# Graph network kernel: the edge network's GpSimd work given to VectorE and ScalarE, and the sum's two parts turned by TensorE

## Chip, cores and metric

The kernel runs on one core of one Trainium2 chip. The metric is the device time of one execution in microseconds, as the median of several runs. A core has TensorE (matrix multiplies, "PE" in the rows), VectorE ("DVE"), ScalarE ("ACT"), GpSimd ("POOL") and SyncE ("SP", which here only issues DMA transfers). Each engine works through its own instructions in order and waits on semaphores for the others.

## The reference

Four graph layers follow each other, each with a residual and a layer norm, on 3125 nodes of 64 features and 53125 edges. The change lies in the second layer:

```python
def _L1_gnn_ref(x, edge_index, edge_attr, W1, b1, W2, b2, W3, b3, W4, b4):
    row, col = (edge_index[0], edge_index[1])
    h = jnp.concatenate([x[row], edge_attr], axis=1)
    h = jax.nn.relu(h @ W1 + b1)          # 128 wide, one row per edge
    h = h @ W2 + b2
    agg = scatter_mean(h, col, x.shape[0])
    g = jnp.concatenate([x, agg], axis=1)
    g = jax.nn.relu(g @ W3 + b3)
    return g @ W4 + b4
x = _layernorm(x + _L1_gnn_ref(x, edge_index, edge_attr_32, ...), axis=-1)
```

## The kernel before

Nodes are in 25 tiles of 125. Edges are sorted into 25 blocks d by the tile of their target; a block has 26 sub-tiles j of 128 edge slots. Gathering and scattering are matrix multiplies with one-hot matrices. The second layer's edge network goes block by block, and each block in seven groups g: six of four sub-tiles (512 columns of 128 hidden features each), and one of two (256 columns). So it has 175 steps, `step = 7 * d + g`. Every engine has this step loop written out with its own offsets; the order of work on an engine is the order of the loop body. One step does:

- TensorE (L3022, "px"): gathers the source nodes' projection with the one-hot of the source, in three bf16 pieces, 12 matmuls (6 for the narrow group), into one of four PSUM banks.
- VectorE (L3216, "add"): adds the edges' own part from e1_in and writes `pre`, of which there are three.
- ScalarE (L3144, "relu"): writes the ReLU, rounded to fp32r, as the first half of `act_two`, of which there are four.
- The remainder ("rest"), exact ReLU minus rounded ReLU, is the second half of `act_two`. For g in 1, 3, 5 VectorE makes it from `pre` (L3199). For g in 0, 2, 4, 6 ScalarE writes the exact ReLU into `whole` (L3150) and GpSimd subtracts (L3109).
- The one-hots of the target come from memory in bf16 and are copied to fp32r `hot_e`, of which there are four: by GpSimd for five groups of a block (L3099), by ScalarE for g in 1, 5 (L3153).
- TensorE (L3035, "sum"), three steps later: 4 matmuls (2 for the narrow group) add both halves to a PSUM bank, 256 columns wide. The whole block adds up there.

After a block, in step g = 4 of the next one, VectorE adds the bank's two 128-column parts into `both` (L3234); TensorE transposes `both` in g = 5, after that step's px and sum (L3043, "turn"); VectorE scales it into `agg` in g = 6 (L3242, "agg"). The one-hot of the next block's sources is made by VectorE in g = 1 (L3193, "src").

In TensorE's body a step is px(step), sum(step - 3), turn, then the chunk's parts. In VectorE's it is add(step), rest(step - 1), src, and then the rest:

```python
for step in range(E_STEPS):
    ...
    pe.wait_ge(sem("e1_added"), step - 3)      # TensorE: px(step) overwrites the bank of step - 4
    ...
    dve.wait_ge(sem("px_got"), step + 1)       # VectorE: add(step)
```

Every four tiles (a chunk c) the node network W3, W4, the layer norm and the tables of the third layer are woven in, at fixed offsets from `hid_step(c) = 7 * (last tile + 1) + 7`: HID (L3053, L3054, four matmul records, waits for agg) at +0, OUT (L3062) at +3, EVICT and the norm's head on VectorE at +4 to +7 (L3256, L854 to L861), its end at +11 (L928, L929), TURN (L3071) at +13, HUP (L3080) at +17, LEFT on VectorE (L3270, L3271) at +21, LOW (L3275) at +25. The pattern repeats every four blocks; below, block b0 is the one in whose g = 0 HID lies, and b1, b2, b3 follow.

Of the kernel before, what the change touches and what calls it, by code (L numbers as in the profile page):

```python
# [7 lines left out]
F32 = mybir.dt.float32  # L8
# [6 lines left out]
AX = mybir.AxisListType.X  # L15
# [133 lines left out]
def build(nc, I, out):  # L149
# [23 lines left out]
    with ExitStack() as ctx:  # L173
# [134 lines left out]
        whole = [y1[:, (13 + 4 * k) * HID:(17 + 4 * k) * HID] for k in range(2)]  # L308
        both = [y1[0:NP_, (11 + k) * HID:(12 + k) * HID] for k in range(2)]
# [2513 lines left out]
        REST_BY_POOL = (0, 2, 4, 6)  # L2823
        CAST_BY_ACT = (1, 5)
# [50 lines left out]
        def sp_edge2(sp):  # L2875
            sp.wait_ge(sem("deg_stored"), 16)
            sp.wait_ge(sem("e1_made"), 8 * (NT - 1) + 7)
            for half in range(2):
                sp.wait_ge(sem(f"e1_stored{half}"), 16 * NT)
                sp.wait_ge(sem(f"ids_stored{half}"), 16 * (NT // 2 + 1 - half))  # L2880
                sp.wait_ge(sem(f"hot_stored{half}"), 16 * (NT // 2 + 1 - half))
            sp.dma_start(xt_rows[C:C + 1, :], deg_out[1].rearrange("i p -> (i p)").unsqueeze(0))\
                .then_inc(sem("deg_back"), 16)
            for d in range(NT):
                if d >= 2:
                    sp.wait_ge(sem("src_hot"), d - 1)
                sp.dma_start(src_row[d % 2], row_of_ids(d, 1)).then_inc(sem(f"ids_back{d % 2}"), 16)
                if d == 0:
                    sp.wait_ge(sem("z_mm"), 3 * NT)
                if d >= 2:  # L2890
                    sp.wait_ge(sem("hot_pool"), casts_e(7 * (d - 1) - 1, False))
                    sp.wait_ge(sem("hot_act"), casts_e(7 * (d - 1) - 1, True))
                sp.dma_start(hot_in[d % 2].rearrange("p j n -> p (j n)"), hot_out[d])\
                    .then_inc(sem(f"hot_back{d % 2}"), 16)
                if d >= 2:
                    sp.wait_ge(sem("e1_added"), 7 * (d - 1))
                sp.dma_start(e1_in[d % 2], e1_out[d]).then_inc(sem(f"e1_in{d % 2}"), 16)
                for c in range(NCH):
                    if d == (0 if c < 2 else 4 * c - 2):
                        if c >= 2:  # L2900
                            sp.wait_ge(sem("agg_read"), CH * (c - 1))
                        sp.dma_start(rcp_row[c % 2][:, 0:chunk(c) * NP_],
                                     deg_out[0, c * CH:c * CH + chunk(c), :].rearrange("i p -> (i p)")
                                     .partition_broadcast(128)).then_inc(sem(f"rcp_in{c % 2}"), 16)
            sp.wait_ge(sem("src_hot"), NT)
            sp.dma_start(row_s, row_of_ids(0, 1)).then_inc(sem("ids_back0"), 16)
            sp.dma_start(row_d, row_of_ids(0, 0)).then_inc(sem("ids_back0"), 16)

        def rests(s, pool):

            return sum((k % 7 in REST_BY_POOL) == pool for k in range(s + 1))

        def casts_e(s, act):

            return sum((k % 7 in CAST_BY_ACT) == act for k in range(s + 1))

        def wait_rest(engine, s):

            pool = s % 7 in REST_BY_POOL
            engine.wait_ge(sem("rest_pool" if pool else "rest_dve"), rests(s, pool))  # L2920

        def wait_hot_e(engine, s):

            act = s % 7 in CAST_BY_ACT
            engine.wait_ge(sem("hot_act" if act else "hot_pool"), casts_e(s, act))
# [75 lines left out]
        def pe_edge2(pe):  # L3001
# [11 lines left out]
            for step in range(E_STEPS):  # L3013
# [12 lines left out]
                if LAG <= step < G7 + LAG:  # L3026
# [4 lines left out]
                    wait_hot_e(pe, s)  # L3031
                    pe.wait_ge(sem("act_relued"), s + 1)
                    wait_rest(pe, s)
# [6 lines left out]
                if at == 0 and 1 <= d <= NT:  # L3040
                    d -= 1
                    pe.wait_ge(sem("both_added"), d + 1)
                    nc.tensor.transpose(bank(4 + d % 2, NP_, 2 * HID), both[d % 2], ident[0:NP_, 0:NP_])\  # L3043
# [48 lines left out]
        def cast_hot(engine, op, s, name):  # L3092

            d, g = divmod(s, 7)
            js = groups(d)[g]
            engine.wait_ge(sem(f"hot_back{d % 2}"), hot_landed(d, 0))
            if s >= NE:
                engine.wait_ge(sem("act_summed"), s - NE + 1)
            op(hot_e[s % NE][:, 0:len(js), :], hot_in[d % 2][:, js[0]:js[0] + len(js), :]).then_inc(sem(name), 1)  # L3099

        def pool_edge2(pool):
            for s in range(G7 + 1):
                if s < G7 and s % 7 not in CAST_BY_ACT:
                    cast_hot(pool, nc.gpsimd.tensor_copy, s, "hot_pool")
                r = s - 1
                if r >= 0 and r % 7 in REST_BY_POOL:
                    n = len(groups(r // 7)[r % 7])
                    pool.wait_ge(sem("act_relued"), r + 1)
                    nc.gpsimd.tensor_tensor(act_two[r % 4][:, 0:n, 1, :],  # L3109
                                            whole[rests(r, True) % 2][:, 0:n * HID].rearrange("p (k h) -> p k h", h=HID),  # L3110
                                            act_two[r % 4][:, 0:n, 0, :].bitcast(F32), ALU.subtract)\
                        .then_inc(sem("rest_pool"), 1)

# [7 lines left out]
        def act_edge2(act):  # L3121
# [15 lines left out]
            for step in range(E_STEPS):  # L3137
                if step < G7:
# [7 lines left out]
                    if g in REST_BY_POOL:  # L3146
                        n = rests(step, True)
                        if n > 2:
                            act.wait_ge(sem("rest_pool"), n - 2)
                        ins = A(whole[n % 2][:, 0:m], pre[step % 3][:, 0:m], ACT.Relu)  # L3150
                    ins.then_inc(sem("act_relued"), 1)
                    if g in CAST_BY_ACT:
                        cast_hot(act, lambda to, of: A(to, of, ACT.Copy), step, "hot_act")  # L3153
# [20 lines left out]
        def dve_edge2(dve, chain):  # L3174
# [21 lines left out]
            def rest(s):  # L3196
# [5 lines left out]
                    .then_inc(sem("rest_dve"), 1)  # L3202

            src_tables(0)
            for step in range(E_STEPS):
                if step < G7:
# [5 lines left out]
                    if step >= 3:  # L3212
                        dve.wait_ge(sem("act_relued"), step - 2)
                        if (step - 3) % 7 not in REST_BY_POOL:
                            wait_rest(dve, step - 3)
                    V.tensor_tensor(pre[step % 3][:, 0:m], bank(step % 4, m),  # L3216
                                    e1_in[d % 2][:, 4 * g * HID:4 * g * HID + m], ALU.add).then_inc(sem("e1_added"), 1)
                if 1 <= step <= G7 and (step - 1) % 7 not in REST_BY_POOL:
                    rest(step - 1)
# [7 lines left out]
                d, at = divmod(step - LAG - 1, 7)  # L3227
                if at == 0 and 1 <= d <= NT:
                    d -= 1
                    dve.wait_ge(sem("act_summed"), 7 * d + 7)  # L3230
                    if d >= 2:
                        dve.wait_ge(sem("sum_turned"), d - 1)
                    got = bank(4 + d % 2, 2 * HID)[0:NP_, :]
                    V.tensor_reduce(both[d % 2], got.rearrange("p (t h) -> p h t", t=2), AX, ALU.add).then_inc(sem("both_added"), 1)  # L3234
# [11 lines left out]
                if step == G7 + 4:  # L3246
                    dve.wait_ge(sem("rest_pool"), rests(G7 - 1, True))
# [263 lines left out]
        def dve_attention(dve, chain):  # L3511
            dve.wait_ge(sem("act_summed"), G7)
            dve.wait_ge(sem("hot_pool"), casts_e(G7 - 1, False))
            dve.wait_ge(sem("hot_act"), casts_e(G7 - 1, True))
# [375 lines left out]
        def pool_fast(pool):  # L3890
            pool_records(pool, 1)
            pool_edge2(pool)
# [149 lines left out]
```

## Time and profile before

| what | value |
|---|---|
| median of 3 runs | 1653.72 us (1652.78 to 1654.42) |
| the profiled execution's own time | 1656.8 us |
| its span, first to last instruction | 1655.0 us |
| mean granted TensorE clock | 0.857 of full speed |
| edge network's steps, first px to last block's turn | 766.7 to 1049.7 us from the span's start |
| busy over the span: TensorE, VectorE, ScalarE, GpSimd | 76%, 65%, 49%, 40% |

The profile is of one execution; its times are microseconds from the span's start. "Idle before" in a row is the engine's idle time ahead of the instruction and what ended it. Two neighbouring instructions of an engine overlap a little, so the distance of their starts is shorter than the duration of the first.

### The profile page before, as it was taken

The numbers are of one execution on the slowest core, as the hardware profiler recorded it, in microseconds if no ns is written. First come the engines' busy times: TensorE is split into PE (matmuls) and PEld (weight loads), VectorE is DVE, ScalarE is ACT, GpSimd is POOL, SyncE is SP. The second block draws the span as 40 slices with busy tenths as digits, with TensorE's granted clock in tenths as the row PEclk, the third lists the DMA queues.
The fourth block names the chain that finished last, engine by engine and source line by source line (L and its number), as shares of the span: only waits on it lengthen the run. The fifth ranks groups of instructions, "written<-read, shape, count | busy, mean of one in ns | idle before, by whom it ended". The sixth has DMA issues, their size and how long they took to land.

```text
span 1655.0 us, 46737 instructions
## 1 busy us (share of the span) xinstructions
PE 1256.5 (76%) x19204; PEld 1134.4 (69%) x19205; DVE 1072.6 (65%) x2449; ACT 814.5 (49%) x2162; POOL 669.5 (40%) x733
## 2 busy tenths in 40 slices
PE   5764452626263689997988888789999989989896
PEld 2653342525252568996878777679999988889896
DVE  8333332425252543467878888688888878978886
ACT  5053442525252532115766666456666657555554
POOL 2777777777777700003878777200100100000000
PEclk9566665767666689997999999899999997999998
DMA  6935555747474858355878778466666503445442
GB/s 193 367 120 206 201 203 187 258 170 276 154 291 139 297 222 289 141 221 224 346 295 314 301 296 314 166 252 236 241 228 233 209 27 138 167 165 193 153 176 81
DMA packets 86125, 359.59 MB, mean 217 GB/s; under 512 B 23740, under 2 KB 35281, under 8 KB 78929
## 3 DMA queue, kind: packets, MB, share of 16 engines
q1 hardware_dynamic: 72594, 348.83, 57.2%
q0 software_dynamic: 13312, 7.69, 1.8%
q8 instruction: 155, 2.54, 0.6%
q14 instruction: 64, 0.52, 0.1%
HBM read 250.77 MB, written 105.68 MB: 215 GB/s over the span
## 4 chain that ended last, share of the span: by engine, by line
PE 35%; POOL 30%; DVE 15%; issue 14%; ACT 4%; DMA 1%; POOLq 0%; DVEq 0%; SPq 0%; ACTq 0%
POOL recs L2192 25%; PE ps L3706 8%; PE ps L2664 6%; PE ps L3352 6%; POOL rounded L3109 4%; PE ps L3720 3%; PE ps L3022 3%; PE ps L3035 2%; POOL rounded L3099 2%; DVE arena L3294 1%; DVE arena L3295 1%; PE ps L3408 1%; ACT arena L3424 1%; PE ps L3337 1%; DVE arena L673 1%
## 5 line engine op out<-in xcount | busy, mean ns | idle before, releaser
L2192 POOL DMA_INDIRECT recs<-arena x416 | 414.0, 995 | 160.3 <-issue 126.0
L2514 PE MATMUL ps<-ident,arena 128*128 128x128 f32 (+1 forms) x175 | 47.5, 419 | 240.6 <-DVE arena L2381 182.3
L2375 DVE TENSOR_TENSOR arena<-arena 128x25 f32<-128x25 int32 x25 | 5.0, 199 | 310.5 <-DMA arena<-recs 274.0
L2514 PEld LDWEIGHTS ps<-ident,arena 128*128 128x128 f32 (+1 forms) x175 | 32.4, 212 | 248.9 <-issue 242.6
L3706 PE MATMUL ps<-arena 125*128 125x64 bf16 x5850 | 192.2, 194 | 11.1 <-issue 10.9
L3706 PEld LDWEIGHTS ps<-arena 125*128 125x128 bf16 x5850 | 186.3, 98 | 13.8 <-issue 13.6
L3752 ACT ACTIVATE arena<-ps,arena 128x64 f32<-128x64 f32 x650 | 141.6, 334 | 102.8 <-PE ps L3720 102.6
L3099 POOL CAST rounded<-arena 128x512 fp32r<-128x512 bf16 (+1 forms) x125 | 95.1, 778 | 167.3 <-DMA arena<-hot_out 163.1
L3109 POOL TENSOR_TENSOR rounded<-y,rounded 128x512 fp32r<-128x512 f32 x100 | 130.2, 1302 | 75.9 <-ACT y L3150 75.8
L3144 ACT ACTIVATE rounded<-arena 128x512 fp32r<-128x512 f32 (+1 forms) x175 | 104.7, 598 | 98.2 <-DVE arena L3216 97.3
L3022 PE MATMUL ps<-arena 125*128 125x128 bf16 x1950 | 145.9, 227 | 4.2 <-DVE arena L3193 4.2
L3035 PE MATMUL ps<-rounded 128*128 128x256 f32 x650 | 124.2, 312 | 30.5 <-POOL rounded L3109 29.9
L3216 DVE TENSOR_TENSOR arena<-ps,arena 128x512 f32<-128x512 f32 (+1 forms) x175 | 112.5, 648 | 38.7 <-PE ps L3022 36.5
L3352 PE MATMUL ps<-arena,y 128*68 128x125 f32 x984 | 123.0, 276 | 10.3 <-ACT y L3434 5.0
L3022 PEld LDWEIGHTS ps<-arena 125*128 125x128 bf16 x1950 | 121.2, 103 | 13.6 <-issue 7.2
L2664 PE MATMUL ps<-agg,arena 125*128 125x193 bf16 (+1 forms) x1250 | 124.6, 253 | 5.3 <-DVE yn L2682 4.9
L2547 ACT ACTIVATE arena<-arena 128x832 f32<-128x832 f32 x25 | 22.4, 898 | 197.1 <-DMA arena<-recs 197.0
L3035 PEld LDWEIGHTS ps<-rounded 128*128 128x128 f32 x650 | 92.4, 198 | 36.0 <-issue 35.6
L3352 PEld LDWEIGHTS ps<-arena,y 128*68 128x68 f32 x984 | 107.2, 143 | 13.5 <-issue 13.1
L2664 PEld LDWEIGHTS ps<-agg,arena 125*128 125x128 bf16 x1250 | 107.6, 101 | 11.4 <-issue 9.9
L2584 ACT ACTIVATE arena<-ps 128x512 f32<-128x512 f32 (+1 forms) x192 | 83.8, 522 | 41.9 <-PE ps L2539 41.9
L2403 DVE TENSOR_TENSOR arena<-iota,iota_i 128x768 bf16<-128x768 bf16 (+1 forms) x150 | 99.8, 735 | 0.9
(392 smaller groups left out, 2717.8 us busy)
## 6 DMA issues: line engine op xcount, KB each, us to landing
arena<-ids_out SPq DMA_DIRECT2D x100, 832.0 KB, 6.4
arena<-hot_out SPq DMA_DIRECT2D x75, 832.0 KB, 4.8
arena<-e_out SPq DMA_DIRECT2D x25, 1664.0 KB, 8.6
arena<-adj_out SPq DMA_DIRECT2D x41, 800.0 KB, 7.9
e_out<-arena SPq DMA_DIRECT2D x25, 1024.0 KB
hot_out<-arena SPq DMA_DIRECT2D x25, 832.0 KB
adj_out<-arena SPq DMA_DIRECT2D x25, 800.0 KB
e_out<-arena SPq DMA_DIRECT2D x25, 640.0 KB
```

Of the source, the lines that this page charges most:

```text
L2192: nc.gpsimd.indirect_dma_start(out=recs, out_offset=bass.IndirectOffsetOnAxis(ap=slot_row[:, t:t + 1], axis=0), in_=rec_in[:, t, :], in_of ...
L2403: ins = V.tensor_tensor(to[d % 2][:, a:b, :].rearrange("p j (n t) -> p j n t", t=2), steps, twice[d % 2][:, kind, a:b, :].unsqueeze(2).to_ ...
L2664: ins = M(to, blocks[0:NP_, k, :], yp[l % 2][:, k, 0:PIECES * C + (l == 0)], start=k == 0, stop=k == NT - 1, skip_group_check=True)
L3022: ins = M(bank(step % 4, HID, k * HID), src_hot[d % 2][0:NP_, j * SLOTS:(j + 1) * SLOTS], px[:, block_of(d, j), piece, :], start=piece == ...
L3035: ins = M(bank(4 + d % 2, 2 * HID), hot_e[s % NE][:, k, :], act_two[s % 4][:, k, :, :].rearrange("p t h -> p (t h)"), start=j == 0, stop=j ...
L3099: op(hot_e[s % NE][:, 0:len(js), :], hot_in[d % 2][:, js[0]:js[0] + len(js), :]).then_inc(sem(name), 1)
L3109: nc.gpsimd.tensor_tensor(act_two[r % 4][:, 0:n, 1, :], whole[rests(r, True) % 2][:, 0:n * HID].rearrange("p (k h) -> p k h", h=HID), act_ ...
L3144: ins = A(act_two[step % 4][:, 0:m // HID, 0, :], pre[step % 3][:, 0:m].rearrange("p (k h) -> p k h", h=HID), ACT.Relu)
L3216: V.tensor_tensor(pre[step % 3][:, 0:m], bank(step % 4, m), e1_in[d % 2][:, 4 * g * HID:4 * g * HID + m], ALU.add).then_inc(sem("e1_added" ...
L3352: ins = M(bank(6 + d % 2, NP_)[0:ROW, :], xmsg[n % 3][:, k, :], hot32[(7 * d + j // 4) % NH][:, j % 4, 0:NP_], start=j == 0, stop=j == NT, ...
L3706: ins = M(bank(step % 4, C, k * C), hot_r[d % 2][r][0:NP_, j * SLOTS:(j + 1) * SLOTS], px3[:, block_of(d, j), piece, r * C:(r + 1) * C], s ...
L3752: ins = A(xrel[q % 3][:, 0, k, :], bank(q % 4, C, k * C), ACT.Copy, scale=w_all[:, d, j:j + 1])
```

## The change

GpSimd leaves the edge network. VectorE makes all seven remainders of a block. ScalarE copies all seven groups of one-hots, right behind each relu, and no longer writes `whole`. The sum's two parts are no longer added by VectorE: ScalarE copies the whole 256-column bank into `both` (now 256 wide) in g = 4, and TensorE turns both halves with two fp32 matmuls against the identity, which add up in PSUM. All waits on GpSimd's semaphores become waits on ScalarE's or VectorE's.

```diff
-        both = [y1[0:NP_, (11 + k) * HID:(12 + k) * HID] for k in range(2)]
+        both = [y1[0:NP_, (8 + 2 * k) * HID + 512:(10 + 2 * k) * HID + 512] for k in range(2)]
 # SyncE, before the load of hot_in
-                    sp.wait_ge(sem("hot_pool"), casts_e(7 * (d - 1) - 1, False))
-                    sp.wait_ge(sem("hot_act"), casts_e(7 * (d - 1) - 1, True))
+                    sp.wait_ge(sem("hot_act"), 7 * (d - 1))
 # TensorE
-                    wait_hot_e(pe, s)
+                    pe.wait_ge(sem("hot_act"), s + 1)
                     pe.wait_ge(sem("act_relued"), s + 1)
-                    wait_rest(pe, s)
+                    pe.wait_ge(sem("act_rest"), s + 1)
...
-                    nc.tensor.transpose(bank(4 + d % 2, NP_, 2 * HID), both[d % 2], ident[0:NP_, 0:NP_])\
+                    to = bank(4 + d % 2, NP_, 2 * HID)
+                    M(to, both[d % 2][:, 0:HID], ident[0:NP_, 0:NP_], start=True, stop=False)
+                    M(to, both[d % 2][:, HID:2 * HID], ident[0:NP_, 0:NP_], start=False, stop=True)\
                         .then_inc(sem("sum_turned"), 1)
 # GpSimd: pool_edge2 (all its casts and subtractions) is gone
-            pool_edge2(pool)
 # ScalarE
-                    if g in REST_BY_POOL:
-                        n = rests(step, True)
-                        if n > 2:
-                            act.wait_ge(sem("rest_pool"), n - 2)
-                        ins = A(whole[n % 2][:, 0:m], pre[step % 3][:, 0:m], ACT.Relu)
                     ins.then_inc(sem("act_relued"), 1)
-                    if g in CAST_BY_ACT:
-                        cast_hot(act, lambda to, of: A(to, of, ACT.Copy), step, "hot_act")
+                    if g == 0:
+                        act.wait_ge(sem(f"hot_back{d % 2}"), hot_landed(d, 0))
+                    js = groups(d)[g]
+                    A(hot_e[step % NE][:, 0:len(js), :], hot_in[d % 2][:, js[0]:js[0] + len(js), :], ACT.Copy)\
+                        .then_inc(sem("hot_act"), 1)
+                d, at = divmod(step - LAG - 1, 7)
+                if at == 0 and 1 <= d <= NT:
+                    d -= 1
+                    act.wait_ge(sem("act_summed"), 7 * d + 7)
+                    if d >= 2:
+                        act.wait_ge(sem("sum_turned"), d - 1)
+                    A(both[d % 2], bank(4 + d % 2, 2 * HID)[0:NP_, :], ACT.Copy).then_inc(sem("both_added"), 1)
 # VectorE
-                if 1 <= step <= G7 and (step - 1) % 7 not in REST_BY_POOL:
+                if 1 <= step <= G7:
                     rest(step - 1)
...
-                    V.tensor_reduce(both[d % 2], got.rearrange("p (t h) -> p h t", t=2), AX, ALU.add).then_inc(sem("both_added"), 1)
```

## Rows read from the trace of the kernel before

**Rows 1.** The page: the chain that ended last, by line.
```profile
POOL recs L2192 25%; PE ps L3706 8%; PE ps L2664 6%; PE ps L3352 6%; POOL rounded L3109 4%; PE ps L3720 3%; PE ps L3022 3%; PE ps L3035 2%; POOL rounded L3099 2%; DVE arena L3294 1%; DVE arena L3295 1%; PE ps L3408 1%; ACT arena L3424 1%; PE ps L3337 1%; DVE arena L673 1%
```

**Rows 2.** Busy time by window: PE, PEld, DVE, ACT, POOL, clock, DMA share, GB/s.
```profile
956.79:1001.96 45.17, 38.30 (x445) 34.30 (x445) 39.30 (x65) 29.63 (x57) 34.30 (x37) 1.00 0.81 309
```

**Rows 3.** Groups by shape, 911.42 to 1001.96 (eight blocks), VectorE and GpSimd: busy, mean.
```profile
L3199 DVE SCALAR_TENSOR_TENSOR rounded<-arena,rounded 128x512 fp32r<-128x512 f32 x24 | 22.7, 947 | 1.7 <-ACT rounded L3144 1.5
...
L3109 POOL TENSOR_TENSOR rounded<-y,rounded 128x512 fp32r<-128x512 f32 x24 | 34.8, 1451 | 16.2 <-ACT y L3150 16.2
```

**Rows 4.** Timeline of VectorE in a plain block: start, duration, instruction.
```profile
792.90 0.69 DVE L3216 TENSOR_TENSOR arena<-ps,arena 128x512 f32<-128x512 f32 x1
...
795.69 0.69 DVE L3216 TENSOR_TENSOR arena<-ps,arena 128x512 f32<-128x512 f32 x1 [0.42 <-PE ps L3022]
...
799.12 0.69 DVE L3199 SCALAR_TENSOR_TENSOR rounded<-arena,rounded 128x512 fp32r<-128x512 f32 x1
799.73 0.28 DVE L3242 TENSOR_TENSOR agg<-ps,arena 128x125 f32<-128x125 f32 x1
...
801.01 0.69 DVE L3216 TENSOR_TENSOR arena<-ps,arena 128x512 f32<-128x512 f32 x1 [0.41 <-PE ps L3022]
...
802.61 0.69 DVE L3216 TENSOR_TENSOR arena<-ps,arena 128x512 f32<-128x512 f32 x1
```

**Rows 5.** Timeline of TensorE in the same block, the turn and the next px.
```profile
797.88 0.33 PE L3043 MATMUL ps<-ident,y 125*128 125x125 f32 x1
798.04 0.50 PE L3022 MATMUL ps<-arena 125*128 125x128 bf16 x6
```

**Rows 6.** Timeline of ScalarE: a relu, a cast, a PSUM copy.
```profile
796.41 0.63 ACT L3144 ACTIVATE rounded<-arena 128x512 fp32r<-128x512 f32 x1 [0.48 <-DVE arena L3216]
...
990.12 0.61 ACT L3153 ACTIVATE rounded<-arena 128x512 fp32r<-128x512 bf16 x1
990.64 0.40 ACT L3169 ACTIVATE arena<-ps 125x296 bf16<-125x296 f32 x1
```

**Rows 7.** The chain in order of time: eight fp32 matmuls of 125 columns, 16 records.
```profile
1186.24 1.76 PE ps L3352 x16
```

**Rows 8.** Timeline of VectorE and TensorE: src of blocks 1, 4, 5, 6, 7, 23; turns.
```profile
782.54 1.53 DVE L3193 TENSOR_SCALAR arena<-arena,pidx_f 128x3328 bf16<-128x3328 f16 x1
...
811.31 1.08 DVE L3193 TENSOR_SCALAR arena<-arena,pidx_f 128x3328 bf16<-128x3328 f16 x1
...
817.27 0.33 PE L3043 MATMUL ps<-ident,y 125*128 125x125 f32 x1
...
822.72 1.51 DVE L3193 TENSOR_SCALAR arena<-arena,pidx_f 128x3328 bf16<-128x3328 f16 x1
834.28 1.08 DVE L3193 TENSOR_SCALAR arena<-arena,pidx_f 128x3328 bf16<-128x3328 f16 x1
...
846.64 1.08 DVE L3193 TENSOR_SCALAR arena<-arena,pidx_f 128x3328 bf16<-128x3328 f16 x1
...
1027.78 1.08 DVE L3193 TENSOR_SCALAR arena<-arena,pidx_f 128x3328 bf16<-128x3328 f16 x1
...
1034.29 0.33 PE L3043 MATMUL ps<-ident,y 125*128 125x125 f32 x1 [0.19 <-DVE y L3234]
...
1043.30 0.33 PE L3043 MATMUL ps<-ident,y 125*128 125x125 f32 x1
```

**Rows 9.** Timeline: parts of the chunk work on VectorE and TensorE.
```profile
1050.44 0.42 DVE L854 TENSOR_REDUCE stat<-yn 125x4 f32<-125x256 f32 x1
1050.89 0.17 DVE L855 TENSOR_SCALAR stat<-stat 125x4 f32<-125x4 f32 x1
...
991.74 0.46 DVE L3271 TENSOR_TENSOR arena<-ps,arena 125x296 f32<-125x296 f32 x1
...
979.26 0.62 PE L3071 MATMUL ps<-ident,xn 125*64 125x125 f32 x4 [0.48 <-DVE xn L929]
```

**Rows 10.** Timeline of TensorE: a long wait for GpSimd and the sum after it.
```profile
836.63 1.19 PE L3035 MATMUL ps<-rounded 128*128 128x256 f32 x4 [3.01 <-POOL rounded L3109]
```

**Rows 11.** Waits of TensorE, 911.42 to 1001.96: total, times, longest.
```profile
PE ps L3035 <- POOL rounded L3109: 10.1, 9, 3.0
```

More of the change, by code:

```diff
@@ L307, in build @@
         pre.append(e2_at([128, 4 * HID]))
-        whole = [y1[:, (13 + 4 * k) * HID:(17 + 4 * k) * HID] for k in range(2)]
-        both = [y1[0:NP_, (11 + k) * HID:(12 + k) * HID] for k in range(2)]
+        both = [y1[0:NP_, (8 + 2 * k) * HID + 512:(10 + 2 * k) * HID + 512] for k in range(2)]
         ln1_sq = y1[0:NP_, 0:13 * C].rearrange("p (i f) -> p i f", f=C)
@@ L2822, in build @@
         TURN_SUM = 2
-        REST_BY_POOL = (0, 2, 4, 6)
-        CAST_BY_ACT = (1, 5)
         def hi(ap):
@@ L2907, in sp_edge2 @@
             sp.dma_start(row_d, row_of_ids(0, 0)).then_inc(sem("ids_back0"), 16)
[L2909 to L2925, printed above, removed]
         def hid_step(c):
@@ L3090, in dve_split @@
                 V.tensor_tensor(low(at), left(c), mid(at), ALU.subtract).then_inc(sem("tab_low"), 1)
[L3092 to L3112, printed above, removed]
         def act_watt(act):
@@ L3201, in rest @@
                                        in1=act_two[s % 4][:, 0:n, 0, :].bitcast(F32), op0=ALU.max, op1=ALU.subtract)\
-                    .then_inc(sem("rest_dve"), 1)
+                    .then_inc(sem("act_rest"), 1)
             src_tables(0)
@@ L3213, in dve_edge2 @@
                         dve.wait_ge(sem("act_relued"), step - 2)
-                        if (step - 3) % 7 not in REST_BY_POOL:
-                            wait_rest(dve, step - 3)
+                        dve.wait_ge(sem("act_rest"), step - 2)
                     V.tensor_tensor(pre[step % 3][:, 0:m], bank(step % 4, m),
                                     e1_in[d % 2][:, 4 * g * HID:4 * g * HID + m], ALU.add).then_inc(sem("e1_added"), 1)
-                if 1 <= step <= G7 and (step - 1) % 7 not in REST_BY_POOL:
+                if 1 <= step <= G7:
                     rest(step - 1)
@@ L3226, in dve_edge2 @@
                         .then_inc(sem("x_b4"), 1)
[L3227 to L3233, printed above, removed]
-                    V.tensor_reduce(both[d % 2], got.rearrange("p (t h) -> p h t", t=2), AX, ALU.add).then_inc(sem("both_added"), 1)
                 d, at = divmod(step - LAG - TURN_SUM - 1, 7)
@@ L3246, in dve_edge2 @@
                 if step == G7 + 4:
-                    dve.wait_ge(sem("rest_pool"), rests(G7 - 1, True))
                     for k in range(2):
@@ L3512, in dve_attention @@
             dve.wait_ge(sem("act_summed"), G7)
-            dve.wait_ge(sem("hot_pool"), casts_e(G7 - 1, False))
-            dve.wait_ge(sem("hot_act"), casts_e(G7 - 1, True))
+            dve.wait_ge(sem("hot_act"), G7)
             def message(d, q):
```

## Prediction

> **What bounds the kernel now.** I read the page first, for the chain that ended last: the edge network shows in it through GpSimd (L3109, L3099) as much as through TensorE (L3022, L3035) [rows 1]. So GpSimd's subtraction sits on the path, and the question is what sits there without it. The windows come next: in four blocks, 45.17 us, VectorE is busy 39.30 us, TensorE 38.30, GpSimd 34.30, ScalarE 29.63 [rows 2]. No engine is full; the stage is bound by how they wait for each other. The waits name the worst: TensorE waits 10.1 us in eight blocks for GpSimd's remainder [rows 11]. Then the timelines, to follow one block around.
>
> A plain block (no chunk work) takes 9.71 us, add(g=2) to the next block's add(g=2), 792.90 to 802.61. The ring closes through four points: add2 at 792.90, add4 at 795.69 (2.79 us), the turn at 797.88 (2.19), the next block's add1 at 801.01 (3.13), its add2 at 802.61 (1.60) [rows 4, 5]. Behind the turn TensorE has no gap: px6, sum3, px0, sum4, px1, and add1 waits 0.41 us for that px1. So whatever lengthens the turn, or brings it later, lengthens the block.
>
> **Prices.** VectorE: an add or a clean remainder of 512 columns lasts 0.69 us, and the next instruction starts 0.61 us after it (799.12 to 799.73) [rows 4]. Before, remainders last 0.947 us in the mean [rows 3]. With GpSimd idle I take all as clean, 0.61 us from start to start. The bounds are 0.61 and 0.87 (0.947 less the same 0.08 of overlap). No 256-column remainder is in the trace; I take 0.34 us, between nothing and 0.61. src costs 0.99 (1.60 less the add's 0.61), agg 0.20 (0.28 less 0.08) [rows 4].
>
> The trace stretches an operation with two SBUF inputs (L3199) from 0.69 to 0.947 us [rows 3, 4]. The Trainium skill (SBUF — State Buffer, "Who interferes with whom") says that a VectorE instruction with two SBUF inputs shares a read interface with a GpSimd instruction that reads SBUF. The trace agrees with that; by it the stretch goes with GpSimd, and by a stretch of other origin the block would be longer, as in the third rival.
>
> ScalarE: add to relu 0.72 us (795.69 to 796.41), a cast to the next 0.52, a relu to the next 0.53 (0.63 less the same overlap), a PSUM copy of 296 columns 0.40 [rows 4, 6]. That last is my value for the copy of 256 columns into `both`; its bounds are 0 and 0.40.
>
> TensorE: the turn is one record today and holds the next px off by 0.16 us [rows 5]. Two fp32 matmuls of 125 columns are four records; eight such matmuls run as 16 records in 1.76 us, 0.11 each [rows 7], so 0.44 plus some wider weights, 0.48 us. The bounds are 0.16 (as a transpose) and 0.64 (four times 0.16). It adds 0.32 us.
>
> **A plain block after.** Remainders of g = 0, 2, 4, 6 move to VectorE, each queued behind the next step's add.
> - add2 to add4: add2, rest1, add3, rest2, four times 0.61 = 2.44. Before it was 2.79, since the two pieces that stood there were a stretched remainder and a wait of 0.42 for a px held up by GpSimd's rest0. rest0 is now done before src, so this wait goes.
> - add4 to turn: 0.72 + 0.53 + 0.52 + 0.40 + 0.07 for the signal = 2.24, against 2.19. The reduction on VectorE is gone, but the copy stands on ScalarE behind relu4 and the new cast4.
> - turn to the next add1: 3.13 + 0.32 = 3.45.
> - add1 to add2: now add1, rest0, src: 1.60 + 0.61 = 2.21.
> The sum is 10.34 us, 0.63 slower than 9.71. VectorE's own work is 12 x 0.61 + 2 x 0.34 + 0.99 + 0.20 = 9.19, so it idles some 1.1 us a block, at add6 and at add1, waiting for px behind the late turn. In halves: src to turn 0.99 + 2.44 + 2.24 = 5.67, turn to src 3.45 + 1.22 = 4.67.
>
> **Blocks with chunk work.** Into b0: HID lies behind the turn. Before, turn to src is 822.72 - 817.27 = 5.45 [rows 8]; plus 0.32 plus 0.61 is 6.38, and with 5.67 the block takes 12.05. b0 to b1: EVICT and the head of the norm add 0.45 + 0.65 + 0.90 + 0.65 = 2.65 us to VectorE (reduce to scalar is 0.45, the scalar 0.20) [rows 9], which fills the idle; VectorE is full: 9.19 + 2.65 = 11.84. b1 to b2: TURN adds about 0.5 behind the turn [rows 9]: 10.34 + 0.5 = 10.84. OUT and HUP lie in g = 3, where TensorE waits for the copy anyway, and cost nothing; without that wait each would cost some 0.9. b2 to b3: LEFT (0.46) [rows 9] falls where VectorE idles 0.3, and adds 0.2: 10.54. LOW and the end of the norm lie in g = 4, inside the 0.8 of idle before add6, and cost nothing. Four blocks: 12.05 + 11.84 + 10.84 + 10.54 = 45.27, against 45.17 [rows 2].
>
> **The sum over the stage** [rows 8]. To src of block 1: the first adds are held by a slow clock and by GpSimd's first remainders; rest0 is done earlier but queued, I take -0.3, within -1.5 and +1. Blocks 1 to 4 took 28.77 before (782.54 to 811.31), two of them plain at 9.71; the first, at 9.35, still fills, and is put under the -0.3; the other two give +1.26. Block 4 to 5: 822.72 - 811.31 = 11.41 becomes 12.05, +0.64. Blocks 5 to 23: 205.06 before; 4 x 45.27 + 11.84 + 10.84 = 203.76 after, -1.30. Most of this comes from one block, 834.28 to 846.64, 12.36 us, in which a sum took 1.19 us at half clock behind a wait of 3.01 us for GpSimd [rows 10]; I take it as 10.84. Block 23, src to turn: 6.51 becomes 5.67, -0.84. Turn to last turn, without src: 9.01 becomes 3.45 + 0.2 (LEFT) + 1.22 + 2.44 + 2.24 = 9.55, +0.54. Behind it rest6 stands after the next stage's tables, and still ends before the sum that wants it: 0. Together -0.3 + 1.26 + 0.64 - 1.30 - 0.84 + 0.54 = 0.0 us. The span stays 1655.0 and the run 1656.8; the median of the runs shown was 1653.7, which I keep. The stages before and after hold no GpSimd work of this loop, and its DMA loads are issued at the same points: ScalarE's cast6 follows relu6 at once.
>
> **Rivals.** *VectorE is full, and all waits go.* If px ran far enough ahead that the turn's delay is hidden, four blocks would take 4 x 9.19 + 2.65 + 1.6 (LEFT, LOW, end of the norm) = 41.0, 4.2 less, times six: -25, 1628 us; half of it 1641. For it: GpSimd's waits (10.1 us per eight blocks) do go. Against: px may not pass sum(step - 3), nor the turn. The Trainium skill (GPSIMD Engine Reference, "Engine selection") gives two-input elementwise work to VectorE, at about half the time; the trace agrees (1451 against 690 ns), and by the rule this rival would follow. Chance 0.20.
>
> *Slower: the clock falls in the new wait.* Before the turn TensorE now idles 1.6 us in every block: the turn comes 2.24 after add4 starts, rest2 ends 0.08 after that start, and sum2 takes some 0.6. At half clock a block takes 12.36 for 10.84, 1.5 more. In six of 24 blocks that is +9, 1663 us; it decides from three blocks on (4.5 us). For it: it did fall behind 3.01 us. Against: waits of 0.8 in plain blocks did nothing (clock 1.00 in a stretch that has one of 3.0 too) [rows 2, 11]. Chance 0.12.
>
> *Slower: remainders stay stretched,* by something other than GpSimd: 0.26 x 6.5 = 1.7 a block; less the 1.1 of idle that it fills, 0.6 a block or +15, 1669 us; with none of it filled +40. Chance 0.10.
>
> **How the numbers follow.** The sum holds with 0.58: its own range is 1647 to 1660, from the turn (-0.32 to +0.16 a block, times 24) and the start. 0.2% of 1653.7 is 3.3 us, about what a measurement of this kernel can tell from no change. Within the sum I give 0.38 to that band, 0.12 to faster, 0.08 to slower. Faster is 0.12 + 0.20, slower 0.08 + 0.12 + 0.10. The range reaches halfway to the first rival and past the clock's: 1641 to 1664.
>
> **What would show it.** Right: plain blocks of 10.2 to 10.5 us between src starts, four blocks of 45.3; the turn 2.2 us behind add4 and some 0.48 long; L3199 near 0.69 us; TensorE's longest wait in a block ends with ScalarE's copy; add6 and add1 wait for px. Wrong: blocks near 9.2 (first rival), px at twice its length (second), L3199 above 0.8 (third), or a turn that waits for something else, as a late cast.

## The result, and the profile after

The changed kernel takes 1667.47 us (1664.99 to 1668.37, 4 runs) against 1653.48 us (1652.78 to 1654.42, 4 runs). That is 14.0 us more; the ratio on record is 1.0079, with a 95% interval of 1.006 to 1.0098. I had forecast 1653.7 and a range of 1641 to 1664.

The profiled execution of the changed kernel has a span of 1665.9 us, 10.9 more than the profiled execution before. The medians differ by 3.1 us more than the spans, because the profiled execution of the kernel before (1656.8 us) lay above its median. The windows say where the 10.9 us arise. The first fence is the kernel before, the second the changed one; in each, the four windows are: to GpSimd's last indirect DMA issue, from there to VectorE's first src, the edge network up to the next stage's first table, and the rest. The columns are as in [rows 2], the window's length first.

```profile
0.00:584.40 584.40, 302.66 (x2961) 241.60 (x2962) 236.64 (x681) 235.36 (x507) 423.26 (x433) 0.68 0.62 218
584.40:765.51 181.11, 166.10 (x1615) 147.70 (x1614) 94.71 (x240) 46.04 (x95) 0.61 (x1) 0.93 0.61 232
765.51:1045.93 280.42, 242.41 (x2738) 220.53 (x2738) 236.77 (x385) 183.02 (x350) 218.18 (x223) 0.95 0.75 291
1045.93:1655.00 609.07, 545.32 (x11892) 524.61 (x11892) 504.53 (x1146) 350.05 (x1212) 27.49 (x76) 0.96 0.50 179
```
```profile
0.00:594.60 594.60, 300.28 (x2979) 240.49 (x2981) 235.10 (x681) 236.47 (x510) 435.07 (x433) 0.70 0.61 214
594.60:776.05 181.45, 164.95 (x1598) 147.04 (x1595) 94.28 (x239) 45.06 (x91) 0.00 (x0) 0.92 0.61 231
776.05:1055.29 279.24, 241.03 (x2810) 221.94 (x2810) 251.65 (x459) 203.67 (x399) 0.00 (x0) 0.98 0.76 292
1055.29:1665.90 610.61, 543.01 (x11895) 523.12 (x11895) 503.32 (x1146) 349.58 (x1213) 26.23 (x75) 0.96 0.50 178
```

The edge network, the only stage whose code was changed, is 1.2 us shorter. (Among the runs below, the ten profiles with the changed edge network, this one among them, give 278.1 to 279.5 us for it, and the three with the old one 279.9 to 281.5.) The front, the stages up to the last issue, is 10.2 us longer, and the three windows other than the edge network's add 10.2 + 0.3 + 1.5. The front is bound by 416 indirect DMAs that GpSimd issues to place the edge records, one after the other; [rows 1] has them as a quarter of the span's chain. These are the same group before and after:

```profile
L2192 POOL DMA_INDIRECT recs<-arena x416 | 414.0, 995 | 160.3 <-issue 126.0 <-DVE arena L683 33.7 <-DMA recs<-arena 0.6
```
```profile
L2191 POOL DMA_INDIRECT recs<-arena x416 | 425.8, 1024 | 158.7 <-issue 125.9 <-DVE arena L682 32.1 <-DMA recs<-arena 0.6
```

The busy time grows by 11.8 us, the idle before it does not grow (it is 1.6 us less, which leaves the 10.2). The view of the line gives minimum, median and maximum of one issue in ns, and the start of the first and the last, before and after:

```profile
L2192 POOL DMA_INDIRECT recs<-arena x416: 954/958/1634, 43.8 to 583.4; - x139
```
```profile
L2191 POOL DMA_INDIRECT recs<-arena x416: 963/967/1640, 42.2 to 593.6; - x139
```

Every issue is 9 ns dearer, even the cheapest: 416 x 9 = 3.7 us. The other 8.1 us are issues that are stretched: counted in the two traces, 57 last over 1.1 us before and 71 after, and 2 and 13 over 1.6 us. Of the 57 and 71, 51 and 62 overlap VectorE's one-hot of edge ids (L2403, L2402 in the changed kernel), which has two SBUF inputs; in all, 77 and 75 issues overlap it. Timelines of the changed kernel, GpSimd and VectorE:

```profile
461.88 1.19 POOL L2191 DMA_INDIRECT recs<-arena  x1 [0.30 <-issue]
463.37 1.63 POOL L2191 DMA_INDIRECT recs<-arena  x1 [0.30 <-issue]
465.31 1.17 POOL L2191 DMA_INDIRECT recs<-arena  x1 [0.30 <-issue]
466.78 0.96 POOL L2191 DMA_INDIRECT recs<-arena  x1 [0.30 <-issue]
```
```profile
461.66 3.97 DVE L2402 TENSOR_TENSOR arena<-iota,iota_i 128x768 bf16<-128x768 bf16 x6
```

Three issues are stretched while the six VectorE instructions run, and the next is not. The Trainium skill (SBUF — State Buffer, "Who interferes with whom") says of a tensor_tensor that it takes the shared read interface only, and infers that it leaves descriptor generation alone. Taken for the whole issue, the trace doesn't agree: issues of 0.96 us become 1.17 to 1.63 us beside it. But an issue also reads its 128 row numbers from SBUF (`slot_row`), and no run tells that read from the making of descriptors.

**The edge network after** is what the ring said. A plain block, from one src to the next on VectorE, takes 10.32 us:

```profile
803.28 1.08 DVE L3156 TENSOR_SCALAR arena<-arena,pidx_f 128x3328 bf16<-128x3328 f16 x1
804.28 0.68 DVE L3178 TENSOR_TENSOR arena<-ps,arena 128x512 f32<-128x512 f32 x1
804.88 0.68 DVE L3162 SCALAR_TENSOR_TENSOR rounded<-arena,rounded 128x512 fp32r<-128x512 f32 x1
...
806.68 0.69 DVE L3178 TENSOR_TENSOR arena<-ps,arena 128x512 f32<-128x512 f32 x1
...
809.96 0.42 DVE L3178 TENSOR_TENSOR arena<-ps,arena 128x256 f32<-128x256 f32 x1 [0.79 <-PE ps L3000]
...
812.39 0.69 DVE L3178 TENSOR_TENSOR arena<-ps,arena 128x512 f32<-128x512 f32 x1
...
813.60 1.08 DVE L3156 TENSOR_SCALAR arena<-arena,pidx_f 128x3328 bf16<-128x3328 f16 x1
```

add2 to add4 is 806.68 - 804.28 = 2.40 us. add6 waits 0.79 us for a px behind the late turn. ScalarE and TensorE in the same block:

```profile
807.40 0.63 ACT L3102 ACTIVATE rounded<-arena 128x512 fp32r<-128x512 f32 x1
807.94 0.61 ACT L3108 ACTIVATE rounded<-arena 128x512 fp32r<-128x512 bf16 x1
808.46 0.37 ACT L3116 ACTIVATE y<-ps 125x256 f32<-125x256 f32 x1
```
```profile
808.87 0.49 PE L3022 MATMUL ps<-ident,y 125*128 125x125 f32 x2 [1.23 <-ACT y L3116]
809.20 0.39 PE L3023 MATMUL ps<-ident,y 125*128 125x125 f32 x2
809.42 0.50 PE L3000 MATMUL ps<-arena 125*128 125x128 bf16 x6
```

relu4, cast4, the copy, then the turn, for which TensorE waits 1.23 us. add4 to turn is 808.87 - 806.68 = 2.19. The turn takes 0.55 us from its start to px6, where the transpose of [rows 5] took 0.16.

### The profile page after: what moved, and what is told of

Read it like the earlier page. It is cut to its first block, busy times and chain, and to the rows that moved or that the text cites. A ratio compares the mean times of both kernels' runs of the same rounds, so it can differ in the third digit from the quotient of the medians.

```text
span 1665.9 us, 46622 instructions
## 1 busy us (share of the span) xinstructions
PE 1249.3 (75%) x19279; PEld 1132.6 (68%) x19280; DVE 1084.4 (65%) x2524; ACT 834.8 (50%) x2212; POOL 461.3 (28%) x508
## 4 chain that ended last, share of the span: by engine, by line
PE 37%; POOL 25%; DVE 18%; issue 13%; ACT 4%; DMA 1%; POOLq 0%; DVEq 0%; SPq 0%; ACTq 0%
POOL recs L2191 25%; PE ps L3658 9%; PE ps L2663 6%; PE ps L3305 6%; PE ps L3000 3%; PE ps L3672 3%; DVE rounded L3162 2%; PE ps L3013 2%; DVE arena L3178 2%; DVE arena L3247 1%; DVE arena L3248 1%; PE ps L3361 1%; PE ps L3290 1%; ACT rounded L3108 1%; ACT arena L3377 1%
## 5 line engine op out<-in xcount | busy, mean ns | idle before, releaser
L2191 POOL DMA_INDIRECT recs<-arena x416 | 425.8, 1024 | 158.7 <-issue 125.9
L3460 POOL TENSOR_TENSOR y<-y 128x104 f32<-128x104 f32 x25 | 9.3, 372 | 686.8 <-ACT y L3438 686.8
L3658 PEld LDWEIGHTS ps<-arena 125*128 125x128 bf16 x5850 | 187.6, 99 | 16.8 <-issue 16.6
L3000 PE MATMUL ps<-arena 125*128 125x128 bf16 x1950 | 141.6, 223 | 4.2 <-DVE arena L3156 4.2
L3305 PE MATMUL ps<-arena,y 128*68 128x125 f32 x984 | 122.6, 275 | 10.9 <-ACT y L3387 5.0
L3000 PEld LDWEIGHTS ps<-arena 125*128 125x128 bf16 x1950 | 116.3, 100 | 13.2 <-issue 7.2
L3162 DVE SCALAR_TENSOR_TENSOR rounded<-arena,rounded 128x512 fp32r<-128x512 f32 (+1 forms) x175 | 112.9, 645 | 0.0
L3108 ACT ACTIVATE rounded<-arena 128x512 fp32r<-128x512 bf16 (+1 forms) x175 | 102.2, 584 | 0.0
L2402 DVE TENSOR_TENSOR arena<-iota,iota_i 128x768 bf16<-128x768 bf16 (+1 forms) x150 | 99.4, 732 | 0.9
```

Source lines behind the costliest of these rows:

```text
L2191: nc.gpsimd.indirect_dma_start(out=recs, out_offset=bass.IndirectOffsetOnAxis(ap=slot_row[:, t:t + 1], axis=0), in_=rec_in[:, t, :], in_of ...
L2402: ins = V.tensor_tensor(to[d % 2][:, a:b, :].rearrange("p j (n t) -> p j n t", t=2), steps, twice[d % 2][:, kind, a:b, :].unsqueeze(2).to_ ...
L3000: ins = M(bank(step % 4, HID, k * HID), src_hot[d % 2][0:NP_, j * SLOTS:(j + 1) * SLOTS], px[:, block_of(d, j), piece, :], start=piece == ...
L3108: A(hot_e[step % NE][:, 0:len(js), :], hot_in[d % 2][:, js[0]:js[0] + len(js), :], ACT.Copy)\
L3162: V.scalar_tensor_tensor(out=act_two[s % 4][:, 0:n, 1, :], in0=pre[s % 3][:, 0:n * HID].rearrange("p (k h) -> p k h", h=HID), scalar=0.0, ...
L3305: ins = M(bank(6 + d % 2, NP_)[0:ROW, :], xmsg[n % 3][:, k, :], hot32[(7 * d + j // 4) % NH][:, j % 4, 0:NP_], start=j == 0, stop=j == NT, ...
```

## The experiments

Each run below is one profile and one time where nothing else is said. The kernel before, run beside them, gave 1647.9 to 1661.2 us in 30 executions beside e1 to e4 and e9 to e11. Beside the others it ran once each: 1654.10 us (e5 to e8), 1664.26 (e12 to e14), 1658.02 (e15 to e17). So single times say little here, and the runs are read by their profiles. No profile is kept of these executions of the kernel before; the 1664.26 us is where the dearer issues described below would put it, and whether it had them isn't known.

### The same again, and GpSimd's program length

`e1_same` is the changed kernel without an edit.

> The changed kernel again, unchanged. In the first profiles the edge network's own period moved as forecast, but the stage began 10.5 us later, because GpSimd's 416 indirect DMA issues ahead of it cost 1.024 us each in place of 0.995. Theory P (something in the changed program makes each issue dearer): the median issue is 967 ns again, not 958, and the run is 1665 to 1668 us. Theory V (it varies from one execution to the next): the issue's median or the number of stretched ones moves back towards the profile of before, and the first src comes near 766 us.

It took 1666.18 us. The median issue is 967 ns again, and the first src is at 776.5 us. So the price came back with the same program.

```diff
 # e2 (changed kernel); e3 does the same behind pool_edge2 in the kernel before
             pool_records(pool, 1)
+            for _ in range(347):
+                pool.wait_ge(sem("ranked"), PLACES)
             pool_attention(pool)
```

> The changed kernel with 347 waits that are long satisfied put into GpSimd's program where its edge network work stood, so that its program is as long as before. Theory L (the length of GpSimd's own program behind the issues sets their price): the median issue falls back to 958 ns and the first src from 776 to about 766 us, 1655 to 1657 us in all. Theory O (the price comes from the other engines' programs or from how their work falls in time against the issues): 967 ns and 1665 to 1668 us stay.

> The kernel before with the same 347 satisfied waits added behind its edge network work on GpSimd. Theory L: the issue's price moves away from 958 ns, in whichever direction. Theory O: it stays 958 ns and the run 1653 to 1655 us, as the waits take GpSimd's idle time only (some 22 us at most of sequencing, before the next stage first needs it).

The trace shows 174 more wait instructions on GpSimd in each. e2 took 1665.05 us at 967 ns, e3 1655.39 us at 958 ns. The length of GpSimd's program is not it; theory L falls.

### VectorE reduces again

```diff
 # e4 (changed kernel): ScalarE's copy into both is gone
+                    V.tensor_reduce(both[d % 2][:, 0:HID], got.rearrange("p (t h) -> p h t", t=2), AX, ALU.add)
...
-                    M(to, both[d % 2][:, 0:HID], ident[0:NP_, 0:NP_], start=True, stop=False)
-                    M(to, both[d % 2][:, HID:2 * HID], ident[0:NP_, 0:NP_], start=False, stop=True)\
+                    nc.tensor.transpose(bank(4 + d % 2, NP_, 2 * HID), both[d % 2][:, 0:HID], ident[0:NP_, 0:NP_])\
                         .then_inc(sem("sum_turned"), 1)
```

> The changed kernel with the third part undone: VectorE again adds the sum's two parts, in 0.41 us, and TensorE turns the result with one transpose; remainders and casts stay as changed. My reading of the ring: add4 to turn becomes 2 x 0.61 + 0.41 + 0.06 = 1.7 us in place of 2.24, the turn costs 0.16 in place of 0.48, so a plain block takes 10.31 - 0.86, bounded by VectorE's own 9.19 + 0.34: about 9.5 us, and four blocks some 43 in place of 44.9. Rival: the ring is not what sets the period (a copy or VectorE's whole load does), and plain blocks stay above 10 us.

1659.16 us median of 10 runs, 1.0024 times the kernel before (1.0005 to 1.0043). VectorE's timeline of a plain block:

```profile
805.64 1.08 DVE L3147 TENSOR_SCALAR arena<-arena,pidx_f 128x3328 bf16<-128x3328 f16 x1
...
810.24 0.42 DVE L3187 TENSOR_REDUCE y<-ps 125x128 f32<-125x256 f32 x1
810.57 0.69 DVE L3169 TENSOR_TENSOR arena<-ps,arena 128x512 f32<-128x512 f32 x1
...
811.77 0.42 DVE L3169 TENSOR_TENSOR arena<-ps,arena 128x256 f32<-128x256 f32 x1
...
815.07 1.08 DVE L3147 TENSOR_SCALAR arena<-arena,pidx_f 128x3328 bf16<-128x3328 f16 x1
```

The block takes 815.07 - 805.64 = 9.43 us, I had expected 9.5; add6 doesn't wait. VectorE is full here, and the block is 0.28 us shorter than the 9.71 of [rows 4]. Four blocks take 44.1 us, not the 43 that I expected. The stage from first src to first table takes 272.0 us, 7.3 less than in the changed kernel. So the sum's new way (ScalarE's copy and two matmuls, which e4 takes out together) is what holds the changed stage, and the rival that the ring isn't the bound falls. The front is late here too (967 ns, first src at 779.0 us).

### Semaphore numbers, and each part alone

```diff
 # e5 (changed kernel): the fast branch's semaphores are allocated first, in the order of the kernel before
         fast_sems, sorted_sems = {}, {}
+        for k, name in enumerate("rec_in1 rec_in2 ... hot_pool hot_act e1_added ...".split()):
+            by_branch.append(ctx.enter_context(nc.semaphore(f"branch{k}")))
+            fast_sems[name] = by_branch[k]
```

> The changed kernel with its semaphores numbered as in the kernel before (the change removes three and so renumbers most of the later ones, those of the stage in front of the edge network too). Theory S (the numbers or the count of the semaphores set the price of GpSimd's indirect issues): the median issue falls from 967 to 958 ns and the last issue ends near 584 us in place of 594.5 to 598. Theory C (the programs of the other engines do, by length or place): 967 ns stay.

1662.07 us, median issue 971 ns, first src at 780.2: theory S falls.

```diff
 # e6 (kernel before); e6 and e7 also drop the waits on GpSimd that lose their signal
-        REST_BY_POOL = (0, 2, 4, 6)
+        REST_BY_POOL = ()
 # e7 (kernel before)
-        CAST_BY_ACT = (1, 5)
+        CAST_BY_ACT = tuple(range(7))
 # e8 (kernel before): the turn, the copy and a 256-wide both as in the change
```

> The kernel before with one part of the change alone: VectorE makes all seven remainders; GpSimd still makes five casts of a block, VectorE still adds the two parts. In the ring add4 to turn stays about 1.7 to 2.2 us and add1 to add2 grows by 0.61; plain blocks of 9.4 to 9.9 us. For the front: theory C says that one of the three parts switches the issue from 958 to 967 ns, or each moves it a little; theory S that this one (it changes semaphores) does and the casts do; if the issue stays 958 here, the remainders are not it.

> The kernel before with another part alone: ScalarE makes all seven casts, GpSimd keeps four remainders. GpSimd's remainder stays on the ring, so plain blocks stay at 9.5 to 9.8 us. The front as for the remainders alone: 958 or 967 ns tells whether the casts switch it.

> The kernel before with the third part alone: ScalarE copies both halves, TensorE turns them with two fp32 matmuls. GpSimd keeps remainders and casts. add4 to turn stays about 2.2 us or falls (relu4 and then the exact copy into whole stand ahead of the copy: 0.72 + 0.53 + 0.52 + 0.40 = 2.2), the turn costs 0.32 more: plain blocks of 9.71 + 0.3 = 10.0 us. The front: 958 ns if this part has nothing to do with it.

The first three columns are of one profiled execution each, and the times of the first and the last row are medians of 4 runs.

| one part alone | median issue | first src | edge stage | time |
|---|---|---|---|---|
| kernel before | 958 ns | 765.5 us | 280.4 us | 1653.5 us |
| remainders (e6) | 958 | 763.3 | 283.6 | 1653.35 |
| casts (e7) | 967 | 778.8 | 276.5 | 1662.24 |
| turn (e8) | 958 | 766.0 | 285.4 | 1662.94 |
| all three (the change) | 967 | 776.1 | 279.2 | 1667.47 |

The casts alone switch the issue's price. The stage is another matter: the remainders alone make it 3.2 us longer (plain blocks of 10.26 us, where I expected 9.4 to 9.9), the turn alone 4.9 longer (10.1, expected 10.0), the casts alone 3.9 shorter (their three plain blocks take 11.79, 9.02 and 11.08 us; I expected 9.5 to 9.8). The three differences do not add up to the change's -1.2: the parts depend on each other. In e6 GpSimd's casts still stretch VectorE, as its group view shows for eight blocks; below it the remainder in e7, where GpSimd keeps its subtractions and has no casts, and in the changed kernel, where it has neither, all in the same window:

```profile
L3199 DVE SCALAR_TENSOR_TENSOR rounded<-arena,rounded 128x512 fp32r<-128x512 f32 x48 | 35.3, 735 | 0.0
...
L3193 DVE TENSOR_SCALAR arena<-arena,pidx_f 128x3328 bf16<-128x3328 f16 x8 | 10.7, 1343 | 0.0
```
```profile
L3198 DVE SCALAR_TENSOR_TENSOR rounded<-arena,rounded 128x512 fp32r<-128x512 f32 x25 | 20.5, 819 | 1.5 <-ACT rounded L3143 1.1
```
```profile
L3162 DVE SCALAR_TENSOR_TENSOR rounded<-arena,rounded 128x512 fp32r<-128x512 f32 x48 | 32.8, 684 | 0.0
```

The one-hot of the sources (1343 ns in e6) lasts 1082 ns in the changed kernel. So the remainders pay only together with the casts: e4 has these two parts without the third, and its stage is 8.4 us shorter than before, where the casts alone gave 3.9.

### One cast

```diff
 # e9 (changed kernel); e11 is e4 with the same two edits
+        one16 = sb("one16", [1, 8], BF16)
...
             pool_records(pool, 1)
+            nc.gpsimd.tensor_copy(one16[:, :], ones[0:1, 0:8])
             pool_attention(pool)
 # e10 (kernel before), in the five groups of a block that GpSimd casts
+                    else:
+                        A(y1[0:1, 21 * HID + step:21 * HID + step + 1], ones[0:1, 0:1], ACT.Copy)
```

> The changed kernel with one tiny GpSimd cast (8 floats of one partition to bf16 in a scratch tile that nothing reads) put behind the 416 indirect issues. So far the issue's median is 958 ns wherever GpSimd's program holds its CAST instructions (before, remainders only, turn only) and 967 to 971 ns wherever it holds none (changed, casts only, VectorE reduces), although the casts come after all issues. Theory K (it is whether the program holds a CAST for GpSimd at all): with this single one the median is 958 ns again, the last issue ends near 584 us, the first src comes near 765 us, and the run takes some 11 us less: 1655 to 1657 us. Theory A (it is ScalarE's longer program, which holds the casts in their place): 967 ns and 1665 to 1668 us stay.

> The kernel before with 125 more instructions on ScalarE in the edge network, each copying one number to a place that nothing reads, one in each group whose one-hots GpSimd casts; GpSimd keeps its casts. Theory K: 958 ns, the run within 2 us of the kernel before. Theory A: 967 ns, the last issue ends 10 us later, the run near 1665 us.

> VectorE makes all remainders and again adds the two parts, ScalarE casts, one transpose turns the sum, and GpSimd has the one tiny cast. The stage took 272.0 us from first src to the next stage's first table in the run without the tiny cast, against 280.4 before. Theory K: that stage behind a front as before, 8 us below the kernel before: 1645 to 1648 us. Theory A: the front stays 11 to 13 us late and it takes 1657 to 1661 us.

e9 took 1651.0 us (10 runs), 0.9982 times the kernel before (0.9965 to 1.0): one cast of eight numbers, 0.18 us, behind all issues, and the median falls from 1667.5 to 1651.0 us (the kernel before had a median of 1653.5 beside each). That is below the 1655 to 1657 that I expected: the first src comes 13.5 us earlier, not 11. Its GpSimd row for the cast, and the issues' line:

```profile
582.40 0.18 POOL L3845 CAST one<-ones 1x8 bf16<-1x8 f32 x1
```
```profile
L2192 POOL DMA_INDIRECT recs<-arena x416: 954/958/1628, 43.2 to 581.4; - x139
```

Its issue group is busy for 412.7 us and its first src is at 762.6 us. e10, with ScalarE's longer program and GpSimd's casts, stays at 958 ns (1655.8 us): theory A falls. e11 took 1641.07 us (6 runs), 0.9917 times the kernel before (0.989 to 0.9944), the fastest of all: first src at 764.6 us, the stage 270.5 us. I had expected 1645 to 1648.

```profile
L2192 POOL DMA_INDIRECT recs<-arena x416: 954/958/1633, 43.1 to 582.1; - x139
```

### What about the cast it is

```diff
 # e12 (changed kernel): the cast in pool_sort, the branch that isn't taken; one16 as in e9, here and in e14 to e17 (F32 in e16)
+            g.tensor_copy(one16[:, :], ones[0:1, 0:8])
 # e13 (changed kernel): one16 in F32, the copy where e9 has it
 # e14 (changed kernel): one16 alone
```

> The changed kernel with the tiny GpSimd cast in the other branch of the program (the one for inputs that don't fit the fast path), which this input never takes. Theory P (that the program holds a CAST for GpSimd is enough, whether or not it is carried out): the issue's median is 958 ns, the first src near 763 us, 1648 to 1656 us in all. Theory X (it must be carried out): 967 ns and 1662 to 1668 us.

> As the run with one cast, but GpSimd's one small instruction copies 8 floats to floats, without a change of type. Theory K (the CAST): 967 ns, last issue ends 594 to 599 us. Rival I (any further one-input instruction, or one instruction more, does it): 958 ns and 582 to 584 us.

> The changed kernel with the 16-byte scratch tile alone and no further instruction: it moves the arena of all large tiles, out of which the issues read, by 32 bytes. Theory K: 967 ns and a last issue that ends 594 to 599 us. Rival T (the place of the tiles did it): 958 ns and 582 to 584 us.

```diff
 # e15 (changed kernel): the cast as GpSimd's last instruction
             pool_attention(pool)
+            nc.gpsimd.tensor_copy(one16[:, :], ones[0:1, 0:8])
 # e16 (kernel before)
             pool_records(pool, 1)
+            nc.gpsimd.tensor_tensor(one16[:, :], ones[0:1, 0:8], ones[0:1, 8:16], ALU.add)
             pool_edge2(pool)
 # e17 (changed kernel): the cast between issue 104 and issue 105
+            nc.gpsimd.tensor_copy(one16[:, :], ones[0:1, 0:8])
             pool_records(pool, 1)
```

> The changed kernel with the tiny GpSimd cast as the last instruction of GpSimd's fast path, far behind the issues. Theory R (a one-input copy or cast that is carried out at all matters, wherever it stands, so something is kept from one execution to the next or laid out by it): 958 ns, last issue ends 582 to 584 us. Theory N (what matters is which instruction comes next on GpSimd behind the 416 issues; here it is a TENSOR_TENSOR again): 967 ns and 594 to 599 us.

> The kernel before with one tiny GpSimd addition of two inputs (8 floats) between the issues and its casts. Theory N: the next instruction is now a TENSOR_TENSOR, 967 ns, last issue ends 594 to 599 us, the run 1663 to 1668 us. Theory R: the 125 casts are still carried out, 958 ns and about 1654 us.

> The changed kernel with the tiny cast between issue 104 and issue 105. Theory R in its form of a state within an execution: the first 104 issues stay at 967 ns and the later 312 fall to 958. Theory R in its form of a state kept from the execution before: all at 958. Theory N: all at 967, since behind the last issue comes a TENSOR_TENSOR.

| run | a copy or cast that GpSimd carries out behind issue 416 | median issue | last issue starts | time |
|---|---|---|---|---|
| e12, cast in the branch not taken | no | 967 ns | 595.7 us | 1668.53 us |
| e14, tile alone | no | 971 | 598.5 | 1669.59 |
| e17, cast between issues 104 and 105 | no | 970 | 597.7 | 1668.46 |
| e13, copy without change of type | yes | 958 | 581.7 | 1651.76 |
| e15, cast at the very end | yes | 958 | 580.6 | 1650.04 |
| e16, before, an addition first | yes | 959 | 583.3 | 1655.92 |

The line of e17's issues, and of e15's:

```profile
L2192 POOL DMA_INDIRECT recs<-arena x416: 963/970/1647, 42.9 to 597.7; - x139
```
```profile
L2192 POOL DMA_INDIRECT recs<-arena x416: 954/958/1631, 42.2 to 580.6; - x139
```

A change of type isn't needed (theory K, as a matter of the CAST itself, falls to rival I), the tile's place doesn't matter, presence without execution doesn't help (theory P falls), and it isn't the next instruction (theory N falls with e15 and e16). In e15 the copy starts at 1363.9 us, 782 us behind the last of the issues that are cheaper with it, and within one execution that can't be its doing. Two explanations are left, and no run tells them apart. One is theory R's: something outlasts an execution. e17 would then limit it, since a cast with 312 issues behind it helps neither those nor, if anything is carried over, the next execution. The other is that the place of such an instruction in the program changes something when the program is built or loaded; e2, e3, e5, e12 and e14 exclude only the length of GpSimd's program, the semaphores' numbers, a cast in the other branch, and the tile. Whether it must be a copy isn't shown either: the 75 TENSOR_TENSOR that GpSimd carries out behind the issues in the changed kernel don't do it, and no other small instruction was tried there. Every one of the 19 profiles fits this one sentence: the issues cost 958 or 959 ns (median) where GpSimd carries out a one-input copy or cast behind the last issue, and 967 to 971 where it doesn't. Of the five chips that e1 to e17 ran on, four show both prices, so the chip doesn't set it; the fifth (e9 to e11) had only kernels with the lower one.

## Why the prediction was wrong

**The step that failed** is the last of the sum: "The stages before and after hold no GpSimd work of this loop", from which I took nothing for them. The sentence is true, and the conclusion was not. In the profiles the stages before cost 10.5 us more at the first src, 10.2 of it by the end of the 416 issues. What I had put at nothing was a term of the sum: taking the casts from GpSimd alone (e7) brings the dearer issues, and one tiny copy put back behind them (e9) takes them away. [rows 1] had given those issues as a quarter of the chain. I read the row, and asked only whether the change touches them, not what a drift of 1% in each would cost.

**The sum over the stage held.** Forecast 0.0, measured 279.24 against 280.42, -1.2 us. But part of this closeness is luck, since terms that were off cancel. Blocks 1 to 4 took 30.94 us between src starts, 2.17 more than before where I had 1.26, because the block that I left at its 9.35 also became 10.31. Blocks 5 to 23 took 202.04, 3.02 less than before where I had 1.30. The tail behind them gave 0.8 where I had 0.3. Plain block: 10.34 forecast, 10.32 measured. Into b0 12.05 against 12.00 (868.80 to 880.80 between src starts), b0 to b1 11.84 against 11.66, b1 to b2 10.84 against 10.72, b2 to b3 10.54 against 10.54; the four 45.27 against 44.92. Much of the differences is VectorE's pitch, 0.60 us where I took 0.61. Of the ring, add2 to add4 was 2.40 for 2.44, add4 to turn 2.19 for 2.24, the turn to add1 3.52 for 3.45, add1 to add2 2.21 as forecast; the turn held px off by 0.55 us, of which I had said 0.48 within 0.16 and 0.64.

**The remainders** are clean without GpSimd: 684 ns in the mean for [rows 3]'s 947. The third rival (they stay stretched) fell, and the stretch goes with GpSimd's work: 735 ns with its casts alone (e6), 819 with its subtractions alone (e7), 947 with both.

**VectorE is full** was the first rival; in the changed kernel it fell, since add6 waits 0.79 us a block. e4, which gives the turn its old form, comes nearest: 9.43 us a plain block for VectorE's own work of 9.19 + 0.34.

**The clock** was the second rival. TensorE waits 1.23 us before the turn of a plain block, where I had forecast 1.6, and the granted clock rose in the stage from 0.95 to 0.98. The block of 12.36 us at half clock [rows 8, 10] is gone, as I had taken it.

The stages behind took 610.6 us for 609.1. In the 19 profiles this part takes 601.0 to 610.6 us, with either price of the issues, so the 1.5 us says nothing. The other 3.1 us of the measured 14.0 are the profiled execution before, which lay above its median.

By what way a copy behind the last issue, and not one ahead of it, sets the issue's price stays open. Letting the two kernels alternate on one chip could tell whether a state of the execution before does it; no run does this. Nor is it shown how 9 ns an issue leads to 13 to 26 more stretched issues (54 to 58 over 1.1 us in the profiles with the lower price, 71 to 80 in the others). A beat of two engines, issues every 1.27 us against VectorE's one-hots, is my reading, argued and not shown.

## What to carry to other kernels

Where a long row of the same instruction is on the chain (here 416 issues, a quarter of the span), compare its median before and after a change even if the change is elsewhere: with the stretched issues that came with it, 1% in each was worth more than all that the change did in its own stage. When an engine is freed from a loop, check its other stages in the trace before judging the loop. And a sum that moves from one engine to a chain over two (relu, cast, copy, turn) is priced by its place on the ring, not by busy time: undoing that one part gave 7 us of the stage (279.2 to 272.0).

## What the runs showed of the hardware that was not expected

GpSimd's indirect DMA issue (128 rows of 36 floats) lasts 954 ns at least in one kind of program and 963 to 967 in the other, in 19 profiles without exception. In the changed kernel one copy of eight floats of 0.18 us behind the last issue decides which (e9, e13; in e15 as the last instruction). With the stretched ones this is 412 to 415 us against 426 to 430 us for the 416.

Most issues that overlap VectorE's two-input bf16 tensor_tensor (51 of 77 before, 62 of 75 after) last 1.13 to 1.64 us in place of 0.96.

With GpSimd idle, VectorE's next instruction starts 0.60 us after a 512-column add or remainder, and of the turn's two fp32 matmuls of 125 by 128 by 125 the second starts 0.33 us behind the first, the next bf16 matmul 0.22 us behind the second.
